# Feed-forward of a decoder layer: gate and up by seven block products, low halves of the activations by GpSimd

## The edit

A unit's gate (and likewise its up) for one block of 512 tokens is now a 2 x 2 block product: weight blocks A and token blocks B, each cut in two along the 512 contracted values and along its other side, multiplied by Winograd's form of Strassen's scheme with seven block products (P1 to P7) in place of eight. A block product is 12 matmuls of 256 columns (gate and up, two halves of the contraction, three half-by-half terms). The sums of weight blocks (S1 to S4) are made by GpSimd for each unit, those of the token blocks (T1 to T4) by GpSimd once. The seven products land in three PSUM banks, and VectorE puts them together by seven additions into one float32 tile in SBUF that gelu and the multiplication then read and write. The low halves of the activations are made by GpSimd. One unit, not two, is a group; each of its four token blocks is called a pair below. The down projection keeps its matmuls (24 of 512 columns per pair). The layouts of weight halves and token halves in memory change with it. The core of the diff, in order: constants, weight sums, tiles, decoding, GpSimd, TensorE, ScalarE, VectorE:

```diff
-GU = 2
-THIRDS = 3 * GU
+THIRDS = 3
...
+    def sums(self, pool, g, r, c, first):
+        pool.wait_ge(self.s_w32, g * THIRDS + c + 1 + W320)
+        if not first:
+            pool.wait_ge(self.s_wlo, (g - 1) * THIRDS + c + 1)
+        a11, a21, a12, a22 = (self.w32[:, self.slot(r, c), :, o * P:(o + 1) * P] for o in range(4))
+        s1, s2, s4 = (self.s32[:, c, :, o, :] for o in range(3))
+        pool_ = self.nc.gpsimd
+        pool_.tensor_tensor(s1, a21, a22, ALU.add).then_inc(self.s_s1, 1)
+        pool.wait_ge(self.s_s1, g * 2 + c + 1)
+        pool_.tensor_tensor(s2, s1, a11, ALU.subtract).then_inc(self.s_s2, 1)
+        pool_.tensor_tensor(a21, a11, a21, ALU.subtract)
+        pool.wait_ge(self.s_s2, g * 2 + c + 1)
+        pool_.tensor_tensor(s4, a12, s2, ALU.subtract).then_inc(self.s_sums, 1)
...
-    GROUPS = UNITS // GU
-    HC = 2 * GU
+    GROUPS = UNITS
     TB = 4
     TW = B * S // TB
     BT = TW // P
-    SLOTS = TB * HC
-    W_FACTOR = 2.0 ** 14 * W_SCALE
-    GU_OUT = 1.0 / (X_SCALE * W_SCALE)
+    H = TW // 2
+    GATE_UP, DOWN = (0, 1), 2
+    GU_FACTOR, D_FACTOR = 2.0 ** 14 * GU_SCALE, 2.0 ** 14 * W_SCALE
+    GU_OUT = 1.0 / (F_SCALE * GU_SCALE)
+    ACCUMULATED = 1.0 / (W_SCALE * HIDDEN_SCALE)
+    A11, A21_S3, A12, A22, S1, S2, S4 = range(7)
+    B11, B21, B22, T1, T3, T2, T4 = range(7)
+    XOPS = 7
...
+        w_hi, w_lo = (sb(f"ff_w_{s}", [P, 2, 2, 2, 7, P], F16) for s in ("hi", "lo"))
+        d_hi, d_lo = (sb(f"ff_down_{s}", [P, 2, 2, D], F16) for s in ("hi", "lo"))
+        t_sum = sb("ff_x_sums", [P, 3, 2, H], F32)
+        q1, u2, u3, v = (sb(f"ff_{s}", [P, 2, H], F32) for s in ("p1", "p1_p6", "p1_p6_p7", "p1_p6_p5"))
+        cc = sb("ff_gate_up", [P, 2, 2, TW], F32)
+        pA, pB, pC = (st.enter_context(nc.psum_tensor(f"ff_p_{s}", [P, 2, H], F32)) for s in ("a", "b", "c"))
+        pT = st.enter_context(nc.psum_tensor("ff_p_xT", [P, 2, H], F32))
...
+        DECODED_AT = {0: 0, 2: 1, 3: DOWN}
...
+        def decoded_hi(act, g, r, c, first):
+            if c == DOWN:
+                act.wait_ge(weights.s_w32, g * THIRDS + c + 1 + W320)
+                if not first:
+                    act.wait_ge(s_d1, (g - 1) * (TB * BT))
+                nc.scalar.activation(d_hi[:, r], weights.w32[:, weights.slot(r, c)], ACT.Copy, scale=D_FACTOR).then_inc(s_whi, 1)
+                return
+            act.wait_ge(weights.s_sums, g * 2 + c + 1)
+            if not first:
+                act.wait_ge(s_p4, (g - 1) * TB)
+            nc.scalar.activation(plain(w_hi, r, c), weights.w32[:, weights.slot(r, c)], ACT.Copy, scale=GU_FACTOR)
+            nc.scalar.activation(summed(w_hi, r, c), sums32(c), ACT.Copy, scale=GU_FACTOR).then_inc(s_whi, 1)
+        def decoded_lo(dve, g, r, c):
+            dve.wait_ge(s_whi, g * THIRDS + c + 1)
+            w32 = weights.w32[:, weights.slot(r, c)]
+            if c == DOWN:
+                nc.vector.scalar_tensor_tensor(out=d_lo[:, r], in0=w32, scalar=D_FACTOR, in1=d_hi[:, r],
+                                               op0=ALU.mult, op1=ALU.subtract).then_inc(s_wlo, 1)
+                return
+            nc.vector.scalar_tensor_tensor(out=plain(w_lo, r, c), in0=w32, scalar=GU_FACTOR, in1=plain(w_hi, r, c),
+                                           op0=ALU.mult, op1=ALU.subtract)
+            nc.vector.scalar_tensor_tensor(out=summed(w_lo, r, c), in0=sums32(c), scalar=GU_FACTOR, in1=summed(w_hi, r, c),
+                                           op0=ALU.mult, op1=ALU.subtract).then_inc(s_wlo, 1)
...
+                def x_sums(q):
+                    pool.wait_ge(norm.s_xn, BT * (q + 1))
+                    b12 = norm.xn[:, 2:4, 0:H]
+                    nc.gpsimd.tensor_tensor(x_operand(T1), b12, x_operand(B11), ALU.subtract).then_inc(s_t1, 1)
+                    nc.gpsimd.tensor_tensor(x_operand(T3), x_operand(B22), b12, ALU.subtract).then_inc(s_t3, 1)
+                    pool.wait_ge(s_t1, q + 1)
+                    nc.gpsimd.tensor_tensor(x_operand(T2), x_operand(B22), x_operand(T1), ALU.subtract).then_inc(s_t2, 1)
+                    pool.wait_ge(s_t2, q + 1)
+                    nc.gpsimd.tensor_tensor(x_operand(T4), x_operand(B21), x_operand(T2), ALU.subtract).then_inc(s_t4, 1)
+                def hidden_low(p, tb, n):
+                    pool.wait_ge(s_hhi, p * 2 + n + 1)
+                    nc.gpsimd.tensor_tensor(h_lo[:, tb % 2, n], cc[:, n, 0], h_hi[:, tb % 2, n], ALU.subtract).then_inc(s_hlo, 1)
+                def body(g, r, first, last):
+                    if first:
+                        x_sums(0)
+                        x_sums(1)
+                    for tb in range(TB):
+                        p = g * TB + tb
+                        if first and tb > 1:
+                            weights.sums(pool, 1, 1, tb - 2, False)
+                        hidden_low(p, tb, 0)
+                        if first and tb < 2:
+                            norm.reciprocals(pool, tb + 2)
+                        if not first and not last and tb in (0, 2):
+                            weights.sums(pool, g + 1, 1 - r, tb // 2, False)
+                        hidden_low(p, tb, 1)
+                        if first and tb < 2:
+                            x_sums(tb + 2)
+                over_groups(pool, body)
...
+                def product(g, r, tb, first, bank, w, x, done):
                     if first:
+                        pe.wait_ge(s_xlo, XOPS * tb + x + 1)
+                    for c in GATE_UP:
+                        if tb == 0 and w == A11:
+                            pe.wait_ge(s_wlo, g * THIRDS + c + 1)
+                        n = 0
+                        for e in range(2):
+                            for w_, x_ in ((w_hi, x_hi), (w_hi, x_lo), (w_lo, x_hi)):
+                                last = nc.tensor.matmul(bank[:, c, :], w_[:, r, c, e, w, :], x_[:, tb, x, e, :],
+                                                        start=(n == 0), stop=(n == 5))
+                                n += 1
+                    last.then_inc(done, 1)
+                def down(g, r, tb, first, n, tiles):
+                    q = g * TB + tb
+                    if n == 0 and tiles[0] == 0:
+                        if tb == 0:
+                            pe.wait_ge(s_wlo, g * THIRDS + DOWN + 1)
+                        if first and tb == 0:
+                            pe.wait_ge(s_xlo, 2 * XOPS)
+                    pe.wait_ge(s_hlo, q * 2 + n + 1)
+                    for t in tiles:
+                        if n == 0 and not (first and tb == 0):
+                            pe.wait_ge(s_acc, (q - 1) * BT + t + 1)
+                        for m, (h_, w_) in enumerate(((h_hi, d_hi), (h_hi, d_lo), (h_lo, d_hi))):
+                            last = nc.tensor.matmul(pD[t][:], h_[:, tb % 2, n, t * P:(t + 1) * P], w_[:, r, n, :],
+                                                    start=(n == 0 and m == 0), stop=(n == 1 and m == 2))
+                        if n == 1:
+                            last.then_inc(s_d1, 1)
+                    if n == 0 and tiles[-1] == BT - 1:
+                        last.then_inc(s_d0, 1)
+                def pair(g, r, tb, first):
+                    p = g * TB + tb
+                    start = first and tb == 0
+                    def before(n, tiles):
+                        if tb:
+                            down(g, r, tb - 1, first, n, tiles)
+                        elif not first:
+                            down(g - 1, 1 - r, TB - 1, first, n, tiles)
+                    def prepare(*at):
+                        for k in at:
+                            transposes(tb + 1, k)
+                    ahead = first and 0 < tb < TB - 1
+                    if not start:
+                        pe.wait_ge(s_c12, p)
+                    product(g, r, tb, first, pA, A11, B11, s_p1)
+                    if start:
+                        transposes(0, T2)
+                    else:
+                        pe.wait_ge(s_u3, p)
+                    product(g, r, tb, first, pC, S2, T2, s_p6)
+                    if start:
+                        transposes(0, T4)
+                    else:
+                        pe.wait_ge(s_c21, p)
+                    if ahead:
+                        prepare(0)
+                    product(g, r, tb, first, pB, A12, B21, s_p2)
+                    if ahead:
+                        prepare(1)
+                    before(0, (0, 1, 2, 3))
+                    if ahead:
+                        prepare(2)
+                    pe.wait_ge(s_c11, p + 1)
+                    product(g, r, tb, first, pB, S1, T1, s_p5)
+                    pe.wait_ge(s_q1, p + 1)
+                    product(g, r, tb, first, pA, S4, B22, s_p3)
+                    if start:
+                        prepare(0, 1)
+                    if ahead:
+                        prepare(3)
+                    before(1, (0, 1))
+                    if ahead:
+                        prepare(4)
```

(197 more changed lines are left out.)

289 lines of the change are left out of this document (97 added, 192 removed).

## What the kernel has to compute

```python
x = x + _L0_ffn_ref(_layernorm(x, axis=-1), ...)

def _L0_ffn_ref(x, gate_W_packed, gate_scales, up_W_packed, up_scales, down_W_packed, down_scales):
    xt = x.reshape(B * S, H)                            # 2048 x 512
    Wg = dequant_nvfp4(gate_W_packed, gate_scales)      # 4096 x 512
    Wu = dequant_nvfp4(up_W_packed, up_scales)          # 4096 x 512
    Wd = dequant_nvfp4(down_W_packed, down_scales)      # 512 x 4096
    gate = jnp.einsum('th,nh->tn', xt, Wg)
    up = jnp.einsum('th,nh->tn', xt, Wu)
    gelu = jnp.tanh(0.7978845608028654 * (gate + 0.044715 * gate ** 3)) * gate * 0.5 + gate * 0.5
    out = jnp.einsum('tn,hn->th', gelu * up, Wd)
```

## Baseline

| | |
|---|---|
| time, median of 3 runs | 1634.01 us (1631.03 to 1639.26) |
| time of the profiled execution | 1631.57 us |
| its span | 1629.8 us |
| TensorE busy | 1502.8 us (92%) |
| VectorE busy | 980.3 us (60%) |
| ScalarE busy | 498.4 us (31%) |
| GpSimd busy | 329.6 us (20%) |
| granted TensorE clock, mean | 0.97 |

### One profiled run, no edit

One profiled execution on the slowest core, in us unless ns is written; L12 is line 12 of the kernel. 1 busy time (PEld: TensorE's weight loads), 2 busy tenths in 40 slices (PEclk: granted clock), 3 DMA queues, 4 the chain that ended last, 5 costly groups with the idle time before them and its releaser, 6 DMA issues.

```text
span 1629.8 us, 21957 instructions
## 1 busy us (share of the span) xinstructions
PE 1502.8 (92%) x8624; PEld 747.4 (46%) x8624; DVE 980.3 (60%) x1401; ACT 498.4 (31%) x769; POOL 329.6 (20%) x209
## 2 busy tenths in 40 slices
PE   4778888759999958999999999999999999999998
PEld 2555656524444434444444444444444444444443
DVE  5879888749999996653562562462463463363222
ACT  3756667722222223321221121221221121121111
POOL 3546656736666600000000000000000000000000
PEclk9889999979999979999999999999999999999999
DMA  7566743222111102011020020020020010000001
GB/s 250 156 169 185 202 121 114 63 66 71 39 39 40 32 0 78 1 39 39 6 73 0 1 78 2 0 72 7 1 66 13 1 56 22 0 1 0 27 26 52
DMA packets 60218, 90.05 MB, mean 55 GB/s; under 512 B 4916, under 2 KB 38196, under 8 KB 59608
## 3 DMA queue, kind: packets, MB, share of 16 engines
q1 hardware_dynamic: 52720, 69.76, 14.3%
q10 hardware_dynamic: 7400, 18.89, 4.3%
HBM read 61.31 MB, written 27.26 MB: 54 GB/s over the span
## 4 chain that ended last, share of the span: by engine, by line
PE 60%; DVE 2%; ACT 0%; issue 0%; DVEq 0%; ACTq 0%
PE ff_p_gate L1276 20%; PE ff_p_up L1276 20%; PE ff_p_down L1292 20%; DVE ff_w_lo L1180 0%; DVE ctx_transposed L1376 0%; PE ff_p_xT L1253 0%; DVE weights L867 0%; DVE ff_hidden L1394 0%; ACT ff_hidden_hi L1346 0%; DVE ff_hidden_lo L1399 0%; DVE magnitude_bits L855 0%; ACT norm_t L1176 0%; DVE magnitude_bits L862 0%; DVE sign_bits L856 0%; DVE residual L1370 0%
## 5 line engine op out<-in xcount | busy, mean ns | idle before, releaser
L1394 DVE SCALAR_TENSOR_TENSOR ff_hidden<-ff_p_up,ff_gelu 128x512 f32<-128x512 f32 x128 | 88.5, 691 | 457.3 <-PE ff_p_up L1276 457.3
L1276 PE MATMUL ff_p_gate<-ctx_transposed,norm_t 128*128 128x512 f16 x1024 | 307.6, 382 | 6.6 <-DVE ff_w_lo L1180 3.9
L1276 PE MATMUL ff_p_up<-ctx_transposed,norm_t 128*128 128x512 f16 x1024 | 304.6, 379 | 0.0
L1341 ACT ACTIVATE ff_gelu<-ff_p_gate 128x512 f32<-128x512 f32 x128 | 76.4, 597 | 446.6 <-PE ff_p_gate L1276 446.6
L992 PE MATMUL p_conv<-pairs_hi,toeplitz_halves 128*128 128x512 f16 x640 | 194.8, 382 | 11.7 <-POOL pairs_lo L1011 11.4
L1276 PE MATMUL ff_p_gate<-ctx_transposed,ff_w_lo 128*128 128x512 f16 x512 | 195.6, 382 | 0.0
L1276 PE MATMUL ff_p_up<-ctx_transposed,ff_w_lo 128*128 128x512 f16 x512 | 194.0, 379 | 0.0
L1292 PE MATMUL ff_p_down<-norm_t,ff_hidden_hi 128*128 128x512 f16 x512 | 194.0, 379 | 0.0
L1292 PE MATMUL ff_p_down<-ff_w_lo,ff_hidden_hi 128*128 128x512 f16 x512 | 194.0, 379 | 0.0
L1292 PE MATMUL ff_p_down<-norm_t,ff_hidden_lo 128*128 128x512 f16 x512 | 194.0, 379 | 0.0
L1346 ACT ACTIVATE ff_hidden_hi<-ff_hidden 128x512 f16<-128x512 f32 x128 | 80.6, 630 | 320.9 <-DVE ff_hidden L1394 320.9
(11 more groups left out here) (142 smaller groups left out, 2101.1 us busy)
## 6 DMA issues: line engine op xcount, KB each, us to landing
qk_rows<-qk SPq DMA_DIRECT2D x96, 128.0 KB, 2.0
qk_stacked<-qk_rows SPq DMA_DIRECT2D x64, 192.0 KB, 2.9
codes<-packed SPq DMA_DIRECT2D x16, 768.0 KB
code_scales<-scales SPq DMA_DIRECT2D x16, 768.0 KB
toeplitz_rows<-norm_t ACTq DMA_DIRECT2D x16, 640.0 KB, 5.1
toeplitz_halves<-toeplitz_rows SPq DMA_DIRECT2D x32, 256.0 KB, 3.0
ctx_natural<-ctx_natural_in ACTq DMA_DIRECT2D x8, 512.0 KB, 3.8
ctx_transposed<-ctx_t ACTq DMA_DIRECT2D x4, 1024.0 KB, 6.2
```

The costliest lines, as they stand in the source:

```text
L1276: last = nc.tensor.matmul(bank[:], w[:, r, hc // 2, third, e, cols], x_[:, q, e, tokens], start=(m == 0), stop=(m == 11))
L1341: nc.scalar.activation(gelu[:, s_], pG[s_][:], ACT.Gelu_apprx_tanh, scale=GU_OUT).then_inc(s_gelu, 1)
L1394: nc.vector.scalar_tensor_tensor(out=hidden[:, s_], in0=pU[:], scalar=GU_OUT * HIDDEN_SCALE, in1=gelu[:, s_], op0=ALU.mult, op1=ALU.mult). ...
```

## On the chip

The edit cost 4.0% of the run time.

The changed kernel takes 1699.92 us (median of 4 runs, 1689.47 to 1701.25) against 1632.52 us before in the same comparison: a ratio of 1.0398, 95% interval 1.0339 to 1.0458. It is slower by 67 us. The profiled execution took 1699.03 us, its span is 1696.7 us (1629.8 us before, so 66.9 us more).

What follows compares the result with a forecast made beforehand. TensorE alone bound the feed-forward before; fed, it would save 83 us. Instead steady units lose 20 us, the first about 16, the last gains 5: 31 us lost, 1663 us, between 1595 and 1700 (slower 0.61).

Steps and rivals of the forecast that it cites:

- The main cause: Steady units: TensorE not kept fed; a four-engine chain makes two pairs of each unit 17 us in place of 14.2.
- the links as listed: Chain in two pairs per unit, from first sum through decoding, gelu and GpSimd's weight sums to next first sum: 17 us.
- The forecast's strongest case for a gain: Steady units: chain shorter than summed, a unit 58 to 59 us, about 1590 us in all; faster had chance 0.29.
- The rival, VectorE's load: VectorE per pair: 13 us of 14.2, order tied to TensorE's, holding the other two pairs at about 14.8; no own chance.
- The step that was mis-sized: the first unit: First unit: 28 operand transposes and halves instead of 16, plus VectorE's load there, cost about 16 us.
- 14 steady units lose 20 us: Steady units: each takes 63.5 us against 62.1 before, so 14 of them lose 20 us.
- The last unit: Last unit of the feed-forward: decodes nothing and gains 5 us.

## Review

### Why the prediction was right in direction and too small in size

The forecast was slower, 1663 us between 1595 and 1700, a loss of about 30 us; measured was 1699.9 us, a loss of 67 us at the upper edge of the range.

**The main cause, as forecast.** TensorE does save the work it was to save: by its matmuls a pair (one unit of 256 hidden values for one token block) was to cost it 14.2 us instead of 15.5, and where nothing is decoded, in the last unit, the pairs do follow each other in 14.35 us. In the steady units it is not kept fed. In two of four pairs a chain over four engines sets the length: first low half on GpSimd, weight sums on GpSimd, their high halves on ScalarE, the second gelu on ScalarE behind them, VectorE's product, then its high half and the copy of P1 on ScalarE, and the next pair's first sum. The forecast for such a pair was 17 us; it is 16.65. That this is so near is in part luck: the links as listed add up to 17.4 us before any handoff, they have GpSimd's second low half (1.2 us) in place of ScalarE's copy of P1 (0.6), and they leave out VectorE's second sum ahead of the decoding (0.7), while the next pair's first sum (0.7) is counted though it belongs to the next pair. Moving nothing but the weight sums, from between GpSimd's two low halves to its idle time ahead of them, brought the kernel from 1699.9 to 1641.7 us and a unit from 62.8 to 58.8. So 58 us hang on the order of two statements on an engine that is idle for three quarters of the time. Without that chain the 14 steady units take 846.8 us, 28 us less than before the change, and the first unit alone keeps the kernel behind. The forecast's strongest case for a gain, a unit of 58 to 59 us and 1590 us in all, thus came true for the undisturbed unit and not for the time: the first unit was priced too low, and the 14 units took 846.8 us and not 14 times 58.8, which is 823.

**The rival, VectorE's load.** The forecast put the other pairs at 14.8 us, held by VectorE; they take 14.4 and 15.1. That VectorE held them is not shown: in the pair of 14.38 us TensorE waits only near its start, 0.9 us for the sums behind the long pair. Behind the chain VectorE does come next: with the low halves back on VectorE the weight sums were off the path, and the kernel still took 1693.2 us, with pairs of 14.8 to 16.8 us and VectorE busy for 86% of them.

**The step that was mis-sized: the first unit.** The prediction said that the first unit "pays for 28 operand transposes and halves instead of 16, and for VectorE's load there: about 16 us". The start and the first unit cost 39 us more than before (17.9 + 107.6 us against 13.8 + 72.5). That sum had counted work; by the trace, what costs is that the work is serial. The next block's statistics, reciprocal root, shift and normalisation run after the pair has ended, and TensorE meets the transposes in its program before the matmuls that could fill the wait (idle 7.3 and 9.0 us), then sends seven operands through one bank. With the preparation of two of the blocks left out the unit took 76.3 us instead of 107.6 and the kernel 1676.3 us instead of 1699.9; that run took away the work together with its order, so the share of the order stays open. Taking only the statistics earlier gained 3 us by the trace, because the next wait, for the bank, took over. The clock falls there too: the granted clock is 0.80 to 0.84 in three of the four pairs, and behind TensorE's idle stretches a block product takes 2.6 us at the lower level in place of 1.3 at the higher. What that cost is not shown: with the preparation left out the fourth pair had a clock of 0.76 and took 19.85 us, as it had at 1.00.

**The second term that was too small: the steady units.** "14 steady units lose 20 us" was made from 63.5 us a unit. An undisturbed unit takes 62.8, less than that, but the 14 took 902.2 us and not 879. Six waits of TensorE at the start of loop iterations, 17.4 us in all, and one of VectorE for a load of scales, 5.2 us, had no place in the sum; together they come to 22.6 us, about the difference of 23. The kernel before shows no such gaps in its loop. Written out without the loop TensorE's waits are gone, but the 14 units are only 3 us shorter, so what they cost in the end stays open.

**The last unit.** It was to gain 5 us; measured from the first operation in it to the end it gained 1.5.

In sum: +39.2 for start and first unit, +27.6 for the steady units, -1.5 for the last, +1.6 ahead of the feed-forward (by the trace, the stage before ends later behind GpSimd's first weight sums): 66.9 us.

### What to carry to other kernels

When work is taken off the engine that bounds a kernel, write the other engines' programs down in order and follow one pass through all of them: an engine that is 25% busy can still set the pace if it does a deferrable job between two urgent ones. Put deferrable work where its engine waits anyway, as soon as its input is there. And price the first pass of a loop by its serial path as well as by its added work: here the term made from work alone was 16 us, and 39 were measured.

### What the runs showed of the hardware that was not expected

VectorE and GpSimd slowed each other where they worked at the same time on operands in SBUF. With the weight sums moved into the stretch in which VectorE decodes, the timeline of that kernel reads:

```profile
1122.30 0.43 DVE L863 TENSOR_SCALAR magnitude_bits<-codes 128x512 uint16<-128x512 uint16 x1
1122.43 0.89 POOL L887 TENSOR_TENSOR weight_sums<-weights 128x256 f32<-128x256 f32 x1 [2.02 <-DVE weights L874]
1122.64 0.95 DVE L864 TENSOR_SCALAR sign_bits<-codes 128x512 uint16<-128x512 uint16 x1
...
1124.14 0.90 POOL L890 TENSOR_TENSOR weights<-weights 128x256 f32<-128x256 f32 x1
1124.38 0.94 DVE L864 TENSOR_SCALAR sign_bits<-codes 128x512 uint16<-128x512 uint16 x1
```

The bit operation takes 0.94 us instead of 0.42, the sum on GpSimd 0.90 instead of 0.73; and VectorE's product of two operands in SBUF, next to a weight sum, took 1.14 us instead of 0.69 in the timeline shown for that kernel's experiment. VectorE's sums with one operand in PSUM kept their 0.69 us next to weight sums. The Trainium skill, "GPSIMD Engine Reference", section "Specifications", says that GpSimd's SBUF interfaces are shared with VectorE and that instructions in a two-port mode or with two SBUF inputs contend; the trace agrees for the product, which has two SBUF inputs. The bit operation has one, and no row shows in which mode it ran.

TensorE stood 1.4 to 5.5 us at the start of each of the six loop iterations behind a jump back, with nothing in the profile that it had to wait for, and at no such place when the units were written out. The Trainium skill, "Runtime: NRT & Kernel Launch", section "Instruction fetch mechanics", says that a taken branch to a target outside the prefetched window forces a fetch of it before execution goes on; by that rule the waits go with the loop, and the trace agrees. No row shows the fetch itself, and the 14 units as a whole gained only 3 us.
